# Weight loads moved from SyncE's queue to GpSimd's, most of them cast on the way in instead of beforehand

**Profiler page.** One profiled execution on the slowest core, in us unless ns is written; L12 is line 12 of the kernel. 1 busy time (PEld: TensorE's weight loads), 2 busy tenths in 40 slices (PEclk: granted clock), 3 DMA queues, 4 the chain that ended last, 5 costly groups with the idle time before them and its releaser, 6 DMA issues.

```text
span 6245.0 us, 78531 instructions; the slowest of 8 cores (6220.0 to 6245.0 us)
## 1 busy us (share of the span) xinstructions
PE 4752.5 (76%) x26582; PEld 2228.4 (36%) x27024; DVE 2308.8 (37%) x4604; ACT 1691.4 (27%) x3075; POOL 44.7 (1%) x94
## 2 busy tenths in 40 slices
PE   1953422554788879999999999999999997666666
PEld 1421101222444434444444444444444443323323
DVE  3010000012444345555555565555555554001001
ACT  4000000000544334444444444444444443000000
POOL 0000000000000000000000000000000000000000
PEclk6976666776899989999999999999999998888888
DMA  9859877111333210000000000000000001222222
GB/s 190 149 100 133 121 122 126 51 68 52 142 119 119 93 73 11 11 11 1 11 11 11 11 1 11 11 11 11 11 1 11 11 4 80 78 84 74 85 84 73
DMA packets 146581, 371.56 MB, mean 59 GB/s; under 512 B 36800, under 2 KB 110784, under 8 KB 132480
## 3 DMA queue, kind: packets, MB, share of 16 engines
q1 hardware_dynamic: 141728, 271.09, 12.9%
q0 software_dynamic: 4480, 95.43, 11.5%
HBM read 417.07 MB, written 139.46 MB: 89 GB/s over the span
## 4 chain that ended last, share of the span: by engine, by line
PE 70%; DMA 13%; DVE 6%; issue 5%; ACT 3%; DVEq 1%; SPq 1%; another core or an unknown queue 0%; ACTq 0%
PE ps L1021 15%; PE ps L946 15%; PE ps L460 8%; PE ps L1250 8%; DMA wbuf<-wqn_c 5%; PE ps L710 5%; PE ps L952 5%; PE ps L999 4%; DMA b2b<-b_c 3%; DMA wbuf<-a_c 2%; PE ps L714 2%; PE ps L1256 2%; PE ps L607 2%; DVEq L61 1%; PE ps L955 1%
## 5 line engine op out<-in xcount | busy, mean ns | idle before, releaser
L946 PE MATMUL ps<-ckvfm,qlat 128*128 128x512 bf16 x4432 | 1079.0, 383 | 63.9 <-ACT probsb L985 29.0
L1021 PE MATMUL ps<-ckvtm,probsT 128*128 128x512 bf16 x4480 | 1089.8, 380 | 28.3 <-DVE stats L964 8.1
L985 ACT ACTIVATE probsb<-ps,stats 128x1024 bf16<-128x1024 f32 (+1 forms) x640 | 652.4, 1019 | 521.1 <-DVE stats L964 520.6
L1250 PE MATMUL ps<-attn_cat,woutb 128*128 128x512 bf16 x2000 | 477.4, 399 | 236.0 <-DMA b2b<-b_c 233.9
L1021 PEld LDWEIGHTS ps<-ckvtm,probsT 128*128 128x128 bf16 x4608 | 418.3, 98 | 599.4 <-issue 174.7
L946 PEld LDWEIGHTS ps<-ckvfm,qlat 128*128 128x128 bf16 x4608 | 422.1, 98 | 497.3 <-issue 109.9
L460 PE MATMUL ps<-cqfm,wbuf 128*128 128x512 bf16 x753 | 244.4, 497 | 377.9 <-DMA wbuf<-wqn_c 376.3
L969 DVE TENSOR_REDUCE stats<-ps 128x1 f32<-128x1024 f32 (+1 forms) x384 | 419.2, 1092 | 36.7 <-issue 2.2
L460 PE MATMUL ps<-xnfmB,wbuf 128*128 128x512 bf16 x1253 | 292.5, 394 | 174.2 <-DMA wbuf<-a_c 167.5
L1250 PEld LDWEIGHTS ps<-attn_cat,woutb 128*128 128x128 bf16 x2048 | 207.6, 102 | 496.9 <-issue 283.0
L999 PEld LDWEIGHTS ps<-idb,probsb 128*128 128x128 bf16 x4608 | 309.7, 98 | 154.0 <-issue 6.8
(11 more groups left out here) (142 smaller groups left out, 4034.0 us busy)
## 6 DMA issues: line engine op xcount, KB each, us to landing
xbuf<-xkv SPq DMA_DIRECT2D x32, 2048.0 KB, 8.9
wout_c<-wout POOLq DMA_DIRECT2D x16, 2048.0 KB, 18.7
woutb<-wout_c SPq DMA_DIRECT2D x16, 2048.0 KB, 8.0
xbuf<-xown SPq DMA_DIRECT2D x8, 2048.0 KB, 18.8
xdb<-xown SPq DMA_DIRECT2D x64, 256.0 KB, 3.1
out_own<-outb SPq DMA_DIRECT2D x64, 256.0 KB, 2.2
wqd_c<-wqd POOLq DMA_DIRECT2D x12, 1024.0 KB, 15.0
wbuf<-wqd_c SPq DMA_DIRECT2D x12, 1024.0 KB, 10.4
```

Of the source, the lines that this page charges most:

```text
L946: st=(rc == 0): e.matmul(o, l, r, start=st, stop=False))
L985: e.activation(o, i, ACT.Exp, bias=b, accum_out=l))
L1021: e.matmul(o, l, r, start=st, stop=sp))
L1250: st=(fc == 0): e.matmul(o, l, r, start=st, stop=False))
```

**Old kernel.**

| | before |
|---|---|
| measured time, median of 2 runs (us) | 6510.9 (6470.56 to 6551.24) |
| profiled execution, its own time (us) | 6246.5 |
| span of its slowest core (us) | 6245.0 |
| TensorE matmul busy (us) | 4752.5 (76%) |
| VectorE / ScalarE busy (us) | 2308.8 / 1691.4 |
| chain that ended last: TensorE / DMA | 70% / 13% |
| moved by DMA, this core (MB) | 371.56 |

**Reference program.**

```python
xn = _layernorm(x)
# attention with a latent KV cache, 32 heads
c_q    = xn @ w_q_down                       # 4096 -> 1536   "q-down"
q_nope = (c_q @ w_q_up_nope)                 # 1536 -> 32*128 "q-up"
q_rope = rope(c_q @ w_q_up_rope)             # 1536 -> 32*64
c_kv   = xn @ w_kv_down                      # 4096 -> 512
k_rope = rope(xn @ w_k_rope)                 # 4096 -> 64
q_lat  = einsum('bhsd,hdr->bhsr', q_nope, w_uk)
scores = (q_lat @ c_kv.T + q_rope @ k_rope.T) / sqrt(192)   # causal
out    = softmax(scores) @ c_kv, times w_uv per head, concatenated, @ w_out
# FFN: 64 rank-16 experts, top 16 gates G per token
h   = einsum('nd,krd->nkr', xn, A)           # "FFN-down"
ffn = einsum('nkr,kdr->nd', h * G[:, :, None], B) * 2
y   = x + out + ffn
```

**Change tried.** The weights of q-down, the router, FFN-down, q-up, the rope queries, the KV projection and the heads are no longer copied to DRAM as bf16. GpSimd issues the loads of the f32 weights straight into the bf16 buffers, the DMA casting on the way. The copies of w_out and B2 remain, but are issued at the start of the KV stage instead of at the start of the kernel, and their loads in the last stage are issued by GpSimd too. The rope queries' weights are loaded in four parts, ahead of q-up instead of after it. The load of a row block of x is split in two, that of the attention result in eight and of the gated FFN activations in two. The barrier between stages now also waits for the casting copies.

```diff
--- before.py
+++ after.py
@@ -129,14 +129,6 @@
-    WQDC = nc.dram_tensor("wqd_c", [12, 128, 4096], BF16, kind="Internal").ap()
...
@@ -146,7 +138,7 @@
         sem_names = ["T", "V", "S", "P", "yx0", "yx1", "ya", "ysb", "ysa",
                      "yq0", "yq1", "yat0", "yat1", "yt0", "yt1",
                      "g0", "g1", "gk0", "gk1", "gk2", "gk3", "gw0", "gw1",
-                     "yd0", "yd1", "yo0", "yo1", "gc"]
+                     "yd0", "yd1", "yo0", "yo1", "gc", "gq"]
         sems = {nm: es.enter_context(nc.semaphore(nm)) for nm in sem_names}
         kb = KB(sems)
 
@@ -310,30 +302,6 @@
                   inc=(sem_name, 16))
             return 16 * use(sem_name)
 
-        gcm = {}
-        _gclast = [0]
-
-        def cast(tag, dst, srcw):
-            if _gclast[0]:
-                kb.wait("gpsimd", "gc", _gclast[0])
-            gcm[tag] = _gclast[0] = dma("gpsimd", "gc", dst, srcw)
-
-        for i in range(12):
-            cast(("wqd", i), WQDC[i], WQD[i])
-        cast(("wrt", 0), WRTC[:], WRT[:])
-        for i in range(8):
-            cast(("a2", i), A2C[i], A2[i])
-        for i in range(32):
-            cast(("wqn", i), WQNC[i], WQN[i])
-        for i in range(2):
-            cast(("wqr", i), WQRC[i], WQR[i])
-        cast(("wkvc", 0), WKVCC[:], WKVC[:].rearrange("p c j -> p (c j)"))
-        cast(("wuk", 0), WUKC[:], WUK[:])
-        cast(("wuv", 0), WUVC[:], WUVT[:])
-        for i in range(16):
-            cast(("wout", i), WOUTC[i], WOUT[i])
-            cast(("b2", i), B2C[i], B2[i])
-
         dma("sync", "ya", idb[:], C_IDB[:])
         dma("sync", "ya", idf[:], C_IDF[:])
         dma("sync", "ya", mU[:], C_MU[:])
@@ -349,7 +317,8 @@
             sx = f"yx{slot}"
             kb.wait("sync", "V", lnfree[("V", slot)])
             kb.wait("sync", "S", lnfree[("S", slot)])
-            nl = dma("sync", sx, xbuf[slot][:], xsrc_row_ap)
+            dma("sync", sx, xbuf[slot][:, 0:2048], xsrc_row_ap[:, 0:2048])
+            nl = dma("sync", sx, xbuf[slot][:, 2048:4096], xsrc_row_ap[:, 2048:4096])
             xb = xbuf[slot][:]
             kb.wait("vector", sx, nl)
             kb.raw("vector", lambda e, xb=xb: e.reduce_sum(ST["xsum"], xb[:, 0:2048], AX))
@@ -423,8 +392,6 @@
             snap = dict(kb.cnt)
             for eng in KB.ENGS:
                 for nm, v in snap.items():
-                    if nm == "gc":
-                        continue
                     kb.wait(eng, nm, v)
 
         xnfmB3 = view3(xnfmB[:], 1024)
@@ -443,10 +410,8 @@
             for oi in range(n_out_groups):
                 slot = oi % 2
                 g = f"g{slot}"
-                kb.wait("sync", "T", wfree[slot])
-                dstb, srcw, mk = src_fn(oi, slot)
-                kb.wait("sync", "gc", gcm[mk])
-                dma("sync", g, dstb, srcw)
+                kb.wait("gpsimd", "T", wfree[slot])
+                dma("gpsimd", g, *src_fn(oi, slot))
                 pp = oi % 2
                 kb.wait("tensor", g, 16 * uses[g])
                 kb.guard(2 * pp, 2 * pp + 1)
@@ -463,7 +428,7 @@
                 evac_fn(oi, pp, tm)
 
         def cq_src(oi, slot):
-            return (wbuf[slot][:], WQDC[oi], ("wqd", oi))
+            return (wbuf[slot][:], WQD[oi])
 
         def cq_lhs(oi, slot, dc):
             return view3(wbuf[slot][:], 128)[:, dc, :]
@@ -480,9 +445,8 @@
         b_proj(0, 12, xnfmB3, 32, None, cq_lhs, cq_src, cq_evac, "cq")
 
         slot = 0
-        kb.wait("sync", "T", wfree[slot])
-        kb.wait("sync", "gc", gcm[("wrt", 0)])
-        dma("sync", "g0", wbuf[0][:, 0:2048], WRTC[:])
+        kb.wait("gpsimd", "T", wfree[slot])
+        dma("gpsimd", "g0", wbuf[0][:, 0:2048], WRT[:])
         kb.wait("tensor", "g0", 16 * uses["g0"])
         kb.guard(0, 1)
         fns = []
@@ -546,7 +510,7 @@
         gdup_done = dma("sync", "ya", gdup[64:128, :], gdup[0:64, :])
 
         def h_src(oi, slot):
-            return (wbuf[slot][:], A2C[oi], ("a2", oi))
+            return (wbuf[slot][:], A2[oi])
 
         def h_evac(oi, pp, tm):
             slot = oi % 2
@@ -562,8 +526,16 @@
 
         b_proj(0, 8, xnfmB3, 32, None, cq_lhs, h_src, h_evac, "h")
 
+        kb.wait("gpsimd", "T", wfree[0])
+        kb.wait("gpsimd", "T", wfree[1])
+        for qrt in range(4):
+            dma("gpsimd", "gq",
+                wqrb[:, qrt * 6144:(qrt + 1) * 6144],
+                WQR[qrt // 2][:, (qrt % 2) * 6144:(qrt % 2 + 1) * 6144])
+        wqr_loaded = 16 * uses["gq"]
+
         def qn_src(oi, slot):
-            return (wbuf[slot][:, 0:1536], WQNC[oi], ("wqn", oi))
+            return (wbuf[slot][:, 0:1536], WQN[oi])
 
         def qn_evac(oi, pp, tm):
             slot = oi % 2
@@ -580,21 +552,13 @@
 
         b_proj(0, 32, cq3, 12, None, cq_lhs, qn_src, qn_evac, "qn")
 
-        kb.wait("sync", "T", wfree[0])
-        kb.wait("sync", "T", wfree[1])
-        kb.wait("sync", "gc", gcm[("wqr", 1)])
-        for half in range(2):
-            dma("sync", "g0",
-                wqrb[:, half * 12288:(half + 1) * 12288], WQRC[half])
-        wqr_loaded = 16 * uses["g0"]
-
         qro_free = {0: 0, 1: 0}
         for tc in range(8):
             tsl = tc % 2
             kb.wait("sync", "V", qro_free[tsl])
             dma("sync", f"yt{tsl}", ctab[tsl][:], COSQ[tc * 128:(tc + 1) * 128, :])
             tab_n = dma("sync", f"yt{tsl}", stab[tsl][:], SINQ[tc * 128:(tc + 1) * 128, :])
-            kb.wait("tensor", "g0", wqr_loaded)
+            kb.wait("tensor", "gq", wqr_loaded)
             kb.wait("tensor", "V", qro_free[tsl])
             kb.guard(0, 1, 2, 3)
             fns = []
@@ -658,8 +622,18 @@
 
         slab3P = [view3(slabA2[0][:], 256), view3(slabA2[1][:], 256)]
         ckvfm3 = view3(ckvfm[:], 4096)
-        kb.wait("sync", "gc", gcm[("wkvc", 0)])
-        wkv_loaded = dma("sync", "g0", wkvcb[:], WKVCC[:])
+        wkv_loaded = dma("gpsimd", "g0", wkvcb[:], WKVC[:].rearrange("p c j -> p (c j)"))
+
+        _gclast = [0]
+
+        def cast(dst, srcw):
+            if _gclast[0]:
+                kb.wait("gpsimd", "gc", _gclast[0])
+            _gclast[0] = dma("gpsimd", "gc", dst, srcw)
+
+        for gi in range(16):
+            cast(WOUTC[gi], WOUT[gi])
+            cast(B2C[gi], B2[gi])
 
         lnfree[("V", 0)] = kb.cnt["V"]
         lnfree[("V", 1)] = kb.cnt["V"]
@@ -880,10 +854,9 @@
             h4 = h % 4
             kb.wait("sync", "T", qn_free[hs])
             nq = dma("sync", f"yq{hs}", qnopeb[hs][:], QNS[:, h, :])
-            kb.wait("sync", "T", wk_free4[h4])
-            kb.wait("sync", "gc", gcm[("wuv", 0)])
-            dma("sync", f"gk{h4}", wukb4[h4][:], WUKC[h * 128:(h + 1) * 128, :])
-            nk = dma("sync", f"gk{h4}", wuvb4[h4][:], WUVC[h])
+            kb.wait("gpsimd", "T", wk_free4[h4])
+            dma("gpsimd", f"gk{h4}", wukb4[h4][:], WUK[h * 128:(h + 1) * 128, :])
+            nk = dma("gpsimd", f"gk{h4}", wuvb4[h4][:], WUVT[h])
             load_done[h] = (nq, nk)
 
         def emit_qlat(h, banks):
@@ -1216,8 +1189,11 @@
         kb.wait("sync", "yat0", c_yat0)
         kb.wait("sync", "yat1", c_yat1)
         kb.wait("sync", "ysb", b_ysb)
-        dma("sync", "ya", view3(attn_cat[:], 1024), ATS[:])
-        d_pre = dma("sync", "ya", view3(hgD[:], 1024), HGS[:])
+        for ai in range(8):
+            dma("sync", "ya", attn3[:, 4 * ai:4 * (ai + 1), :],
+                ATS[:, 4 * ai:4 * (ai + 1), :])
+        dma("sync", "ya", hg3[:, 0:4, :], HGS[:, 0:4, :])
+        d_pre = dma("sync", "ya", hg3[:, 4:8, :], HGS[:, 4:8, :])
         kb.wait("tensor", "ya", d_pre)
 
         gw_free = {0: 0, 1: 0}
@@ -1231,10 +1207,9 @@
         for dt in range(16):
             ws = dt % 2
             gw = f"gw{ws}"
-            kb.wait("sync", "T", gw_free[ws])
-            kb.wait("sync", "gc", gcm[("b2", dt)])
-            dma("sync", gw, woutb[ws][:], WOUTC[dt])
-            ngw = dma("sync", gw, b2b[ws][:], B2C[dt])
+            kb.wait("gpsimd", "T", gw_free[ws])
+            dma("gpsimd", gw, woutb[ws][:], WOUTC[dt])
+            ngw = dma("gpsimd", gw, b2b[ws][:], B2C[dt])
             kb.wait("tensor", gw, ngw)
             for oc in range(2):
                 pp = pair(oc)
```

**Forecast.** TensorE was taken to wait for weight loads queued behind stores. Gains of 355, 150, 200 and 20 us less 15 gave about 710 off the profiled 6247; with part of the timed runs' 4% spread carried over, 5700 us, range 5480 to 5900.

**Outcome.** New time over old: 0.905, so faster.

The changed kernel is faster: the ratio to the kernel before is 0.905, 95% interval 0.901 to 0.908. In part of the executions of either kernel the cores of one die or of both show a lower granted clock, and this ratio is taken over the other runs alone. The fastest timed run took 5645.2 us, against 6251.0 us for the kernel before; the medians over all runs are 6100.6 and 6510.9. The profiled executions took 6246.5 us before and 5636.5 after, a difference of 610 us.

The account below looks back on a forecast made before the run.

Parts of the forecast that it names:

- The waits for weights and what ends them: Q-up, FFN-down, last stage: TensorE loses 778 us to loads queued behind stores; GpSimd's store-free queue lets them run ahead.
- FFN-down, 150 us forecast: FFN-down projection, 512 matmuls: gains about 150 us of its 167.5 us wait for weights.
- Q-up, 355 us forecast: Q-up projection: 622 us falls to 267, being 173 for matmuls, 30 for exposed loads, 64 for rope weights.
- The last stage, 200 us: Last stage: loads land in 8.0 us against over 30 us of matmuls; all but the first wait goes, 200 us.
- The smaller terms, 20 us: The rope weights' own wait and less DMA traffic during the first layernorm: together a gain of 20 us.
- The KV stage, 15 us lost forecast: KV stage: casts and the KV weights, now beside the stage's x loads, may cost 15 us.
- The strongest way to the other side: Casting loads land three times later; q-up keeps its wait, q-down and FFN-down expose loads, KV starves: about 6700 us.
- The total: Whole kernel: net about 710 us off the profiled 6247 us, part of the timed runs' 4% spread carried over; 5700 us.

**Why the prediction was right, and where it was not.**

The main cause: weight loads that had stood behind result stores in SyncE's in-order stream now stand in a stream of their own and run one group ahead. With GpSimd made to wait for each group's eviction again, and all else as in the changed kernel, the time went back from 5645.2 to 6228.7 us: 583 us hang on the run-ahead. That this is close to the 6251.0 of the kernel before is in part chance, for q-up came back to 481 us only, of the 622 before, while the last stage went to 1013, above its 967, and the KV stage kept the 188 us that it had lost.

*The waits for weights and what ends them: right.* The prediction took 778 us of TensorE's waits, in q-up, FFN-down and the last stage, as the cost of loads that stand behind stores. FFN-down fell from 288.5 to 113 us and the last stage from 967 to 778. With nothing but the order of SyncE's loads and stores changed in the kernel before, they fell to 111.6 and 779.

*FFN-down, 150 us forecast: 175.5 measured.* The term counted most of the stage's wait for weights (167.5 us) and nothing else. With the wait gone the granted clock of TensorE rose in this stage from 0.71 to 0.98, and its matmuls' busy time fell from 127 us (501 in the records) to 113 us (512) as well.

*Q-up, 355 us forecast: 389.5 measured, and its mechanism was only half named.* The prediction expected the 32 groups to go at q-down's time per matmul once no store stood between their loads, with 30 us for loads that stay exposed and 64 us for the rope weights, now loaded first. The time per group came out as reckoned: a cast load lands in 5.0 us, just less than the 5.35 us of a group's matmuls, and of the 30 us set aside for exposed loads 14 were needed; the rope weights ahead of the first load cost 46.5 us and not 64. But the prediction gave the whole gain to the order. With nothing but the order changed in the kernel before, q-up still took 586.9 us of 622, because the copies through DRAM, from 675 us on those of w_out and B2, held 75.2% of the DMA engines' time beside it and a load took 18.5 us to land. With the copies of w_out and B2 moved into the attention stage as well it took 293, still without any load that casts. In the changed kernel both came together, so the number was near for a reason that was incomplete.

*The last stage, 200 us: 189 measured.* The prediction expected all but the first of that stage's waits for weights to go. They went; a first wait of 47.3 us remained. (The stage's waits less the longest come to 195 us, which the prediction rounded up.)

*The smaller terms, 20 us: about 45.* The prediction named the rope weights' own wait and less DMA traffic in the first layernorm. The layernorm gained 14 us, the rope queries 21, the router 8 and q-down 2.

*The KV stage, 15 us lost forecast: 188 lost. This is the step that failed.* The prediction put the copies of w_out and B2, and the KV weights, beside the KV stage's loads of x as nearly free, and named no row for that price. The DMA share of that stage was 0.32 before, which looks like room; but it is an average over bursts, with slices at 0.7 beside slices at 0. The copies, one behind the other, are a steady load; with them the share was 0.82 to 0.95 in every window up to 1500 us, half a row block of x landed in 27.4 us instead of the 11.8 that it takes without them, and ScalarE, which starts each layernorm on that load, waited 303.1 us instead of 40.1. The row block has only two buffers, and a late load goes straight into the stage's length: in the chain of work that ended last, the loads of x hold 36.8% of this stage and held 3.2% before. Moving the copies alone into the attention stage brought the KV stage from 831 to 663 us and the kernel to 5479.2. The other candidate, the load of x split in two, was not it: undoing it gave back 27 us and left the KV stage at 804. The last 20 us, from 663 to 643, lie at the start of the stage: its first load of x took 43.9 us beside the KV weights, which cast on the way in and took 41.9 to land, where before it took 20.4 beside weights that took 16.0, and the projection's first matmul started 65 us into the stage instead of 47. No run changed the KV weights' load alone.

The Trainium skill, on the page "DMA: Bandwidth & Descriptors", section "Issuing engines are not separate DMA queues", says that transfers started from sync, scalar or gpsimd run on the same 16 DMA engines and interleave. The trace agrees: a second issuing queue freed the loads from the stores, and gave no transfer more room (half a row block of x took 27.4 us beside GpSimd's copies and 11.8 without them).

*The strongest way to the other side,* casting loads that land three times later than the casts in DRAM, did not come: 5.0 us against 4.8. One leg of it did, the KV stage starving on x, but through the copies and not through slow casting loads.

*The total.* The sum of the terms, 710 us off the profiled time, was too good by 100: the KV term was short by 173, and the others gave some 75 more than reckoned. That the predicted 5700 us lies near the measured 5645.2 is luck: 163 us had been added on top because the two timed runs of the kernel before stood 4% above the profiled one, and the comparison shows no such gap (5645.2 us timed, 5636.5 profiled). Without it the sum would have said 5537; two errors cancelled.

**What to carry to other kernels.**

Look in program order at what stands between one load and the next on the engine that issues them: a store that waits for an eviction turns two buffers into one, and moving the load ahead, or to another issuing engine, gives the wait back. Moving bulk copies out of one stage's way puts them in another's: choose the stage whose DMA share is low nearly all the time (0.04 in the attention here, where the 32 copies cost 3 us in one run and 24 in another, most of it beside the stage's opening loads) and not one whose average is low because its loads come in bursts. Where two causes hold the same stage, as order and copies did in q-up, changing one of them alone misleads: the order alone gave 35 us there, the copies gone without the run-ahead (in that run the loads also cast on the way in) 141, and both together 329 (389.5 in the changed kernel).

**What the runs showed that was not expected.**

A cast straight into on-chip memory landed about as soon as one from DRAM to DRAM: 384 KB in 5.0 us against 4.8, and 1024 KB in 10.2 us against 12.1 to 15.0 for the copies at the busy start of the kernel before.

The copies delayed stores as much as loads. In the kernel before, the 256 KB stores of q-up landed in 16.4 us (median) while the copies ran, up to 1090 us, and in 2.0 us afterwards. With nothing but SyncE's order changed, the first groups of q-up, up to 706 us, were paced by the stores, since an eviction waits for the store before it; the loads set the pace only after that.

TensorE's granted clock followed the waits in both directions: 0.71 in FFN-down before, 0.98 after, and 0.77 with GpSimd made to wait for each eviction again, with 131 us of matmul busy time against 113 for the same 512 matmuls.
